# A graph network on one Trainium2 core: histogram on two engines, dense units redistributed over the ticks

**Trace summary.** One profiled execution on the slowest core, in us unless ns is written; L12 is line 12 of the kernel. 1 busy time (PEld: TensorE's weight loads), 2 busy tenths in 40 slices (PEclk: granted clock), 3 DMA queues, 4 the chain that ended last, 5 costly groups with the idle time before them and its releaser, 6 DMA issues. The chain is left out here.

```text
span 3794.1 us, 59515 instructions
## 1 busy us (share of the span) xinstructions
PE 3136.6 (83%) x15249; PEld 2229.6 (59%) x15249; DVE 3253.1 (86%) x8099; ACT 2255.5 (59%) x5539; POOL 2762.0 (73%) x2757
## 2 busy tenths in 40 slices
PE   5769969999979888888888888899899998766662
PEld 3432234444457777677777677777777777544552
DVE  7889957777779999889999899998899999998883
ACT  2210048888867666666666666666666666544452
POOL 7787767777757777577777577776676666777776
PEclk8679979999989999999999999999999999888886
DMA  6966668888856666566666566666555444333331
GB/s 97 127 82 74 78 146 244 239 239 243 238 140 162 150 154 154 145 148 153 153 151 151 139 152 152 151 158 151 140 135 133 133 132 131 104 117 115 112 109 54
DMA packets 714045, 548.80 MB, mean 145 GB/s; under 512 B 434422, under 2 KB 590673, under 8 KB 713711
## 3 DMA queue, kind: packets, MB, share of 16 engines
q1 hardware_dynamic: 625903, 444.35, 46.4%
q0 software_dynamic: 87808, 100.64, 13.7%
HBM read 328.56 MB, written 218.81 MB: 144 GB/s over the span
## 5 line engine op out<-in xcount | busy, mean ns | idle before, releaser
L593 POOL DMA_INDIRECT early<-table,src_row x1176 | 1177.0, 1001 | 499.0 <-issue 371.7
L803 PE MATMUL psum<-gate_w,early 128*128 128x256 f32 x3136 | 744.5, 380 | 0.0
L803 PEld LDWEIGHTS psum<-gate_w,early 128*128 128x128 f32 x3136 | 599.6, 191 | 119.6 <-issue 1.9
L820 PE MATMUL psum<-dense,gate_pair 128*128 128x256 f32 x1960 | 529.5, 393 | 168.4 <-ACT dense L966 168.4
L820 PEld LDWEIGHTS psum<-dense,gate_pair 128*128 128x128 f32 x1960 | 364.5, 193 | 257.4 <-ACT dense L966 209.8
L1357 DVE TENSOR_TENSOR_SCAN early<-early,psum 64x512 f32<-64x512 f32 x392 | 495.9, 1265 | 14.1 <-PE psum L790 12.4
L660 POOL DMA_INDIRECT out_dram<-msgb,rep_idx x392 | 413.9, 1056 | 127.6 <-issue 127.6
L593 POOL DMA_INDIRECT early<-xm,src_node x392 | 384.9, 982 | 147.3 <-issue 119.2
L593 POOL DMA_INDIRECT msgb<-x_dram,early x392 | 404.7, 1032 | 119.4 <-issue 119.4
L593 POOL DMA_INDIRECT early<-edge_rows,edge_idx x392 | 376.9, 961 | 132.3 <-issue 125.9
L827 PE MATMUL psum<-dense,gate_pair 128*128 128x256 f32 x980 | 334.8, 425 | 152.1 <-DVE dense L1400 150.1
(11 more groups left out here) (198 smaller groups left out, 6906.3 us busy)
## 6 DMA issues: line engine op xcount, KB each, us to landing
dense<-table SPq DMA_DIRECT2D x487, 128.0 KB
early<-run_mask SPq DMA_DIRECT2D x196, 256.0 KB
table<-early SPq DMA_DIRECT2D x147, 256.0 KB
early<-table SPq DMA_DIRECT2D x147, 256.0 KB
table<-dense SPq DMA_DIRECT2D x146, 256.0 KB, 4.0
table<-dense SPq DMA_DIRECT2D x292, 128.0 KB
xm<-dense SPq DMA_DIRECT2D x98, 260.0 KB, 4.5
early<-slot_x SPq DMA_DIRECT2D x98, 256.0 KB, 2.9
```

The lines of the kernel that those rows point to most:

```text
L593: pool.indirect_dma_start(out=o, out_offset=None, in_=rows, in_offset=bass.IndirectOffsetOnAxis(ap=idx, axis=0)).then_inc(s, 16)
L803: mm = nc.tensor.matmul(slot_gates[k % 2][:, u, :], X[k % 2][:, u * P:(u + 1) * P], gate_w[:, :], start=False, stop=(u == 3), skip_group_c ...
L820: mm = nc.tensor.matmul(bank[5][:, g * BW:(g + 1) * BW], gate_pair[:, g * P:(g + 1) * P], hTb[m % 3], start=True, stop=True)
```

**Starting point.**

- time, median of 3 runs: 3803.61 us (3796.07 to 3808.1)
- the profiled execution, its own time: 3795.85 us
- its span in the profile: 3794.1 us
- busy: TensorE / VectorE / ScalarE / GpSimd: 3136.6 / 3253.1 / 2255.5 / 2762.0 us
- histogram, about 282 to 480 us: VectorE busy of each 60 us: 56 to 57 us
- first stage, 550 to 1030 us: TensorE / ScalarE / VectorE busy: 445 / 415 / 339 of 480 us
- step 3, 2160 to 2640 us: TensorE / VectorE / GpSimd busy: 428 / 441 / 363 of 480 us
- step 4, 2900 to 3190 us: TensorE / VectorE / GpSimd busy: 267 / 276 / 195 of 290 us
- after the slots, 3250 to 3700 us: TensorE / VectorE / GpSimd busy: 291 / 405 / 346 of 450 us

**Reference program.**

```python
i, j = (edge_index[0], edge_index[1])            # src, dst
msg_base = jax.nn.relu(edge_attr @ W1.T + b1) @ W2.T + b2
for _ in range(4):
    msg = msg_base * h[j]
    agg = jax.ops.segment_sum(msg, i, num_segments=N)
    h = _gru_cell(agg, h, W_ih, b_ih, W_hh, b_hh)
return _layernorm(x + h)
```

**Patch.** It touches four places. The histogram counts with "less than" instead of "equal", so that neighbouring columns are subtracted afterwards: VectorE builds 294 of the 392 tiles (values 0 and 2, one column more), and ScalarE 98 (with Sign, values -1 and 1): 9 early and 89 beside VectorE. For that the columns are split ahead of the sort, and the passes of `mlp` move into the sort or ahead of the histogram. The first stage takes 59 units of step 2 instead of 49 (157 units in all instead of 147), so 470 dense units remain instead of 490; its stores of gathered rows and the ticks at which it takes edge rows are spread anew. In the loop of ticks no dense unit runs in the four ticks around the last slot of steps 1 to 3, and those of step 4 run in three of four ticks while slots run. A dense unit of step 4 leaves its last addition (n + z * (h - n)) to TensorE, which sums both terms and x in PSUM with a third product. Slot groups are normalized in pairs every 4 ticks instead of 3.

```diff
 LO = A_TILES * 8
+LO1 = LO + 1
 
 NEWTON_OPS = 10
 GALL = GROUPS * STEPS
@@ -55,25 +56,44 @@
 DENSE = 9800
 NYB = 10
 NOL = 4
-ROW_AT = 12
-ROW_STEP = 43
-XI_BEFORE = 47
-XI_UNIT = 5
+ROW_AT = 28
+ROW_STEP = 41
+XI_BEFORE = 40
+XI_AT = 0
+XI_STEP = 42
 PAUSE = 8
 NORM_AT = 402
 
 
+MLP_FIRST = 5
+MLP_TURNS = (0, 2, 0, 2, 0, 2, 1, 2, 1, 2, 1, 2, 2, 3, 0, 5, 0, 5, 0, 6, 0, 5, 0, 0)
+
+HIST_EARLY = 9
+HIST_DVE = (TILES - HIST_EARLY) * 10 // 13
+HIST_ACT = TILES - HIST_DVE
+
+
 def a_units():
 
-    units = [(1, 0), (1, 1), (1, 2), (2, 0)]
-    for j in range(4, A_TILES + 2, 2):
-        units += [(1, i) for i in (j - 1, j) if i < A_TILES] + [(2, j - 2)]
+    units, at, due, j = [], {}, [], 0
+    while j < A_TILES or due:
+        late = due and len(units) - at[due[0]] >= 3
+        if late and (units[-1][0] == 1 or len(units) - at[due[0]] >= 4 or j == A_TILES):
+            units.append((2, due.pop(0)))
+        elif j < A_TILES:
+            at[j] = len(units)
+            units.append((1, j))
+            if j % 5 not in (1, 3):
+                due.append(j)
+            j += 1
+        else:
+            units.append((2, due.pop(0)))
     return units
 
 
 def dense_units():
 
-    units = [(2, j) for j in range(B_TILES) if j // 2 % 2 == 1]
+    units = [(2, j) for j in range(B_TILES) if j // 2 % 5 in (1, 3)]
     return units + [(3, j) for j in range(B_TILES)] + [(4, j) for j in range(B_TILES)]
 
...
-        MLP_FIRST = 5
-        MLP_SORT = MLP_FIRST + sum(w for _, w in TURNS)
-        MLP_TILES = (TILES - 16) // (GROUPS + 1 - MLP_SORT)
-
+        assert len(TURNS) == len(MLP_TURNS)
+
+        LO_HALVES = ((0, LO // 2), (LO // 2, LO1 - LO // 2))
...
+        ENDS = [AT[2 * GROUPS * t - 1] + d for t in range(1, STEPS) for d in (-2, -1, 0, 1)]
+        UNIT_AT = [tick for tick in range(len(TICK)) if tick not in ENDS]
+        UNIT_AT = [tick for n, tick in enumerate(UNIT_AT) if n < NB or tick % 4 != 3]
+        UNIT_AT += range(len(TICK), len(TICK) + ND - len(UNIT_AT))
+        UNIT = {tick: m for m, tick in enumerate(UNIT_AT)}
+
+        def unit_at(tick):
+
+            return UNIT.get(tick)
+
+        def units_to(tick):
+
+            return sum(1 for at in UNIT_AT if at <= tick)
+
+        def norm_group_at(tick):
+
+            m = UNIT.get(tick)
+            return (m - NB) // 4 if m is not None and m >= NB and (m - NB) % 4 == 3 else None
...
-        DENSE_TICKS = ND + 12
-        TICKS = max(len(TICK) + 4, DENSE_TICKS, NORM_AT + 3 * PAIRS + 1)
+        DENSE_TICKS = UNIT_AT[-1] + 13
+        TICKS = max(len(TICK) + 4, DENSE_TICKS, NORM_AT + 4 * PAIRS + 1)
...
-                while xi_at < (i // 2 - 1 if i < MLP_SORT else 22 + 5 * (i - MLP_SORT) // 2):
+                while xi_at < i // 2 - 1:
...
-                if n >= XI_UNIT and xi_at < GROUPS:
+                if xi_at < GROUPS and n >= XI_AT + XI_STEP * (xi_at - XI_BEFORE) // 16:
...
+            def count_act(a):
+
+                pe.wait_ge(S["signs_ready"], a + 1)
+                for h, (at, cols) in enumerate(LO_HALVES):
+                    mm = nc.tensor.matmul(bank[6 + h][:, 0:cols], act_hi[a % 3], act_lo[a % 3][:, at:at + cols],
+                                          start=(a == 0), stop=(a == HIST_ACT - 1), skip_group_check=True)
+                mm.then_inc(S["signs_used"], 1)
+
+            def count_dve(d):
+
+                pe.wait_ge(S["ones_ready"], d + 1)
+                for h, (at, cols) in enumerate(LO_HALVES):
+                    mm = nc.tensor.matmul(bank[6 + h][:, 0:cols], one_hi[d % 4], one_lo[d % NOL][:, at:at + cols],
+                                          start=False, stop=False, skip_group_check=True)
+                mm.then_inc(S["ones_used"], 1)
+
+            done = counted = 0
+            while counted < HIST_EARLY:
+                count_act(counted)
+                counted += 1
...
-            for c in range(TILES):
-                pe.wait_ge(S["ones_ready"], c + 1)
-                for h in range(2):
-                    mm = nc.tensor.matmul(bank[6 + h][:, 0:LO // 2], one_hi[c % 4], one_lo[c % NOL][:, h * (LO // 2):(h + 1) * (LO // 2)],
-                                          start=(c == 0), stop=(c == TILES - 1), skip_group_check=True)
-                mm.then_inc(S["ones_used"], 1)
-                if c % MLP_TILES == MLP_TILES - 1 and done <= GROUPS:
-                    mlp(done)
-                    done += 1
             while done <= GROUPS:
                 mlp(done)
                 done += 1
+
+
+            for d in range(HIST_DVE):
+                count_dve(d)
+                if counted - HIST_EARLY < (d + 1) * (HIST_ACT - HIST_EARLY) // HIST_DVE:
+                    count_act(counted)
+                    counted += 1
+            assert counted == HIST_ACT
+
...
             def back_b(m):
-                pe.wait_ge(S["b_h"], m + 1)
+
+                if m < NB:
+                    pe.wait_ge(S["b_h"], m + 1)
+                else:
+                    pe.wait_ge(S["b_gated"], m + 1)
                 if m >= 1:
                     pe.wait_ge(S["b_rows"], m)
-                pe.wait_ge(S["b_turn_copied"], min(m + 4, ND))
+                pe.wait_ge(S["b_turn_copied"], units_to(UNIT_AT[m] + 3))
                 for a in range(2):
                     cols = slice(a * P, (a + 1) * P)
                     if m < NB:
                         mm = nc.tensor.transpose(bank[7][:, cols], Db[m % 3][:, cols], ident[:, :])
                     else:
-                        nc.tensor.matmul(bank[7][:, cols], Db[m % 3][:, cols], center_pair[:, :], start=True, stop=False)
-                        mm = nc.tensor.matmul(bank[7][:, cols], xTb[m % 4][:, cols], center_pair[:, :], start=False, stop=True)
+                        nc.tensor.matmul(bank[7][:, cols], Rb[m % 4][:, cols], center_pair[:, :], start=True, stop=False)
+                        nc.tensor.matmul(bank[7][:, cols], xTb[m % 4][:, cols], center_pair[:, :], start=False, stop=False)
+                        mm = nc.tensor.matmul(bank[7][:, cols], Db[m % 3][:, cols], center_pair[:, :], start=False, stop=True)
                 mm.then_inc(S["b_back"], 1)
...
+            def signs(a):
+
+                if a >= 3:
+                    act.wait_ge(S["signs_used"], a - 2)
+                nc.scalar.activation(act_sq[a % 2], iota_hi, ACT.Square, bias=hi_f[:, a:a + 1], scale=-1.0).then_inc(S["hi_squared"], 1)
+                nc.scalar.activation(act_lo[a % 3], iota_lo, ACT.Sign, bias=lo_f[:, a:a + 1], scale=-1.0)
+                act.wait_ge(S["hi_squared"], a + 1)
+                nc.scalar.activation(act_hi[a % 3], act_sq[a % 2], ACT.Relu, bias=ones_f[:, 0:1], scale=-1.0).then_inc(S["signs_ready"], 1)
...
-            for c in range(TILES):
-                if c >= NOL:
-                    dve.wait_ge(S["ones_used"], c - NOL + 1)
-                TS(one_hi[c % 4], iota_hi, hi_f[:, c:c + 1], None, ALU.is_equal)
-                TS(one_lo[c % NOL], iota_lo, lo_f[:, c:c + 1], None, ALU.is_equal).then_inc(S["ones_ready"], 1)
-                if c == 8:
+            for d in range(HIST_DVE):
+                c = HIST_ACT + d
+                if d >= NOL:
+                    dve.wait_ge(S["ones_used"], d - NOL + 1)
+                if d >= 1 and d % 2 == 0:
+
+                    dve.wait_ge(S["ones_ready"], d)
+                TS(one_hi[d % 4], iota_hi, hi_f[:, c:c + 1], None, ALU.is_equal)
+                TS(one_lo[d % NOL], iota_lo, lo_f[:, c:c + 1], 2.0, ALU.is_lt, ALU.mult).then_inc(S["ones_ready"], 1)
+                if d == 8:
...
-            HT = A_TILES // 2
-            dve.wait_ge(S["ones_used"], TILES)
-            for h in range(2):
-                nc.vector.tensor_reduce(s8[:, h * HT:(h + 1) * HT], v3(bank[6 + h][:, 0:LO // 2], HT), AX_X, ALU.add)
-                ins = copy(cnt_f[:, h * (LO // 2):(h + 1) * (LO // 2)], bank[6 + h][:, 0:LO // 2])
-            ins.then_inc(S["s8_ready"], 1)
-            c3, a3 = v3(cnt_f, A_TILES), v3(acc_f, A_TILES)
+
+            dve.wait_ge(S["ones_used"], HIST_DVE)
+            dve.wait_ge(S["signs_used"], HIST_ACT)
+            for h, (at, cols) in enumerate(LO_HALVES):
+                ins = TS(sum_f[:, at:at + cols], bank[6 + h][:, 0:cols], 0.5, None, ALU.mult)
+            mapped(ins)
+            TT(s8, v3(sum_f[:, 0:LO], A_TILES)[:, :, 0:1].rearrange("p t o -> p (t o)"),
+               v3(sum_f[:, 1:LO1], A_TILES)[:, :, GT - 1:GT].rearrange("p t o -> p (t o)"), ALU.subtract).then_inc(S["s8_ready"], 1)
+            mapped(TT(cnt_f, sum_f[:, 0:LO], sum_f[:, 1:LO1], ALU.subtract))
+            acc = acc_f[:, 0:LO]
+            c3, a3 = v3(cnt_f, A_TILES), v3(acc, A_TILES)
...
+                if m1 is not None:
+                    pre_b(m1)
+                if m2 is not None and m2 < NB:
+                    add_b(m2)
```

More of the change, by code:

```diff
@@ L199, in gnn_program @@
         map_f = carve(LO)
[L200 to L203, removed]
         one_hi = [carve(P, BF16) for b in range(4)]
```

(136 more changed lines are left out.)

68 lines of the change are left out of this document (27 added, 41 removed).

**Outcome.** Slower: a run takes 2.1% more time than it did.

The changed kernel takes 3881.59 us (median of 4 runs, 3865.09 to 3893.48) where the kernel before, now with a fourth run, takes 3799.84 us: a ratio of 1.0208, 95% interval 1.0169 to 1.0246. It is slower by about 82 us.

What follows compares the result with a forecast made beforehand. From 1067 us on, GpSimd's chain of indirect DMAs was taken to set the time. Ahead of step 1 -10, pauses -22, step 4 -60, tail +28 us: sum -64 us, about 3740 us, range 3695 to 3785 us.

Steps and rivals of the forecast that it cites:

- the first stage with ten more units: Before step 1: ten more units at 3.8 us each cost 38 us; no more stalling on last x gathers saves about 12.
- Everything ahead of step 1: Histogram and first stage, before 1067 us: savings and the cost of ten more units sum to -10 us.
- The pauses between the steps: GpSimd's three idle times: without dense units the last slots pass faster, 5, 5 and 12 us off, -22 us.
- Step 4: Slots of step 4: less dense work and no additions on VectorE, tick from 5.96 to about 5.3 us, -60 us.
- The tail: From the scatter on: 99 units remain instead of 74, 560 to 570 us instead of 542, +28 us.
- The forecast's unlikely case: Tail ticks stay at 5.3 us, dense tiles hold the scatter 647 us, about 3815 us; chances same 0.05, slower 0.08.
- 98 tiles less on VectorE: Histogram: 98 tiles go from VectorE to ScalarE, worth 48 us before the new wait takes some back.
- The new wait: Histogram on VectorE: a wait at every second tile, expected to take back about 15 of the 48 us.

**Why the kernel became slower where a gain was forecast.**

About 64 us less were forecast; 82 us more were measured. Two parts of the change make the loss: the first stage with ten more units (62 us as the only change of the kernel before) and the dense units of step 4 in only three of four ticks (60 us, with all else of the change kept). The forecast was a sum of four terms, and the profiles of the kernel before and of the changed kernel (69 us apart) show what became of each. Everything ahead of step 1 was to save 10 us and cost 7 (about 27 to 34 in the profiles of four variants with the same front part). The pauses between the steps were to save 22 us; from the start of step 1 to that of step 4, 3 us were saved. Step 4 was to save 60 us and saved 33. The tail, from the first scatter to the end, was to cost 28 us and cost 98. The tail is the step that failed most, and the first stage the next.

**The first stage with ten more units of step 2: 62 us, as the only change of the kernel before.** The forecast took it for 38 us, hidden by an earlier start. A unit did take 3.78 us (median pitch before and after), but three units of step 1 now follow each other at every fifth tile, and short waits come with that: in the profiles of the changed first stage 18 to 23 gaps of 4.4 to 7.9 us, 25 to 34 us over the usual pitch, where the stage before had one stop of 19 us at its start. In the kernel with this change alone, ScalarE waits 16 times behind the start of the stage, 17.2 us in all, for stores of dense tiles (`xm<-dense`), which it did not do before. Step 1, and with it GpSimd's whole chain, began at 1110.6 instead of 1066.6 us. The ten units, their new order and the new spacing of the stores were changed together in this run; what each costs was not measured.

The 20 units of 512 rows that the loop of ticks lost in return gave nothing back there, since in steps 1 to 3 the gathers of GpSimd (392 at 1.25 us, 490 us a step) set the time and not the dense units. It even lost: every unit of step 4, heavier by its normalization, began 20 ticks earlier, so that more of them ran beside the last slots of step 3. The last 20 of these slots had a pitch of 5.97 us instead of 5.66, and the idle time ahead of step 4 rose from 33.8 to 47.6 us. That second effect was not in the forecast at all; that the earlier units cause it follows from the schedule and was not tried by itself.

**Dense units of step 4 in three of four ticks: 60 us.** With units in every tick again, and all else of the change kept, the kernel took 3822.1 instead of 3881.6 us, and no wait for dense tiles was left. The direction had been seen: units pushed behind the slots, and a scatter that may not pass the dense tiles. Two sizes in the sum were wrong. The units left at the start of the scatter were put at 99 instead of 74; there were 105 instead of 83. And the tail was counted as about 122 ticks of 4.6 us; the 105 units took 5.60 us each, and 57 us followed the last. The forecast's unlikely case, ticks that stay at 5.3 us, gave 647 us for the tail, and 645 came; but that agreement is luck, as neither the count nor the length of its ticks was measured so (a unit took 5.83 us before).

An undisturbed unit took even less than the forecast 4.6 us: TensorE waits for ScalarE's copies and ScalarE for TensorE's products, a loop of 4.40 us, 0.45 us more than with two products (3.95), and 63 of the last 95 ticks have this length. The mean is made by the other ticks. Slot groups are normalized in pairs, now every 4 ticks, by a chain of short operations on VectorE that runs ahead of the one TensorE needs. In 22 of the 95 ticks TensorE waited for it, 1.8 us on average, and behind that wait TensorE's granted clock fell (in the tick shown, with 2.00 us of waiting, to 0.61, and to 0.72 in the next). These ticks took 7.88 us on average; 9 of the other 10 that were not short followed one of them and took 6.0 to 6.3 us. In 20 ticks the chain of the dense units, which are normalized in fours, fell into the same tick, as it now has the same period; with pairs every 3 ticks this happened 5 times. With units in every tick again, or with units around the last slots too, the two chains shared 1 tick. TensorE still waited 1.6 to 1.9 us for the chain of the slots, but such ticks took 7.2 and 7.0 us, and a unit 5.49 and 5.42 us. So most of the length over 4.40 us (some 92 of 126 us) comes with the slots' normalization and the lower clock behind it, and sharing the tick adds to it; the other 34 us are in the first eight ticks, beside the last slots. This is read from the traces; no run changed the spacing alone. With VectorE doing the addition again, the kernel took 3857.1 us, 24 us less.

The kernel before was near the edge of this wait, without one "SPq" wait to show it: its last dense unit began 63.4 us ahead of the end, while in the three kernels that wait several times for dense tiles 57 to 58 us follow the last unit. About 6 us were to spare.

**What gained, and how much.** The shared histogram alone gained 24 us (3772.9 us), but not by the route of the forecast, 98 tiles less on VectorE. The new wait took most of their time back (146 waits of 0.26 us, 38 us of 48), and the first stage stands until the gathers of x have come. These ended 21 us earlier (last one at 507.7 instead of 528.4 us), and the end of that stop moved by the same 21 us. Nearly all of it is the one gather that took 18.50 us in the kernel before: 18.54 us in the kernel with the changed first stage alone, which has the old histogram too, and under 1.9 us in each of the six kernels with the shared one. So the gain was partly luck.

With the front part changed, the free ticks around the last slots, TensorE's sum and the pairs every 4 ticks together gained 26 us (3848.0 to 3822.1 us), as long as step 4 ran in every tick. The forecast of 22 us less idle time between steps was too much: the three idle times fell from 24.1, 24.6 and 33.8 us to 21.9, 20.4 and 34.7 in the changed kernel, 5.5 us in all; with dense units around the last slots again they were 24.2, 23.7 and 39.5, so the free ticks are worth 10.5 us of idle time. Step 4 was to lose 60 us; its tick fell from 5.96 to 5.67 us, not to 5.3, and from its first gather to the first scatter it took 33 us less (544.3 instead of 577.5). With units in every tick again its tick stayed at 5.96 us, TensorE with its third product being the full engine now (246 of 250 us).

The account, as differences of successive kernels: -24 (histogram), +75 (first stage, on top of it; 62 by itself), -26 (the other three edits of the loop), +60 (three of four ticks). They lead from the kernel before to the changed one and so add up to the +82 us, but for the spread between measurements; the sum is no test of the causes.

Left open: why the histogram began 9 to 16 us earlier in the one profiled execution of the changed kernel than in other kernels with the same front part, and what held the gather of x. The pitch of a tail tick with and without the 4-tick spacing was not tried by itself either.

**What to carry to other kernels.**

Work that is moved out of a stage bounded by one engine must be priced at the place where it lands: here the receiving stages (the first stage, the tail) were on the path, and the giving one (the slots of steps 1 to 3) was not. Before taking load off the fullest engine, follow one unit through its engines in the timeline: if they hand it round in a loop, the loop sets the least pitch, and an operation moved from the engine outside the loop to one inside makes it longer (3.95 to 4.40 us). Then look at the lengths of single ticks and not at their mean: here 4.40 us in most and 7.88 in nearly every fourth, where a periodic job of another engine stood ahead of the work that the loop needs. A wait that shows zero can still be at its edge; compare what it guards (83 units x 5.83 us and 57 us, 541 us) with what hides it (547 us) before moving either.

**What the runs showed of the hardware.**

A `tensor_scalar` from f16 to bf16 with two operations over 785 columns took 0.42 us, as the one with one operation over 784 did (0.41 us): the odd count and the second operation together cost no more than 0.01 us. The Trainium skill ("VectorE: DVE Perf Modes", section "What auto-detection actually checks") lets a single source in SBUF take two elements at once where the outermost counts of source and destination are both even or equal; 785 against 785 agrees with that.

The wait of VectorE for its own earlier write cost more than the end of the instruction: two tiles took 1.25 us instead of 0.99, 0.26 us a wait, where the forecast had taken 15 us for 146 of them, 0.10 us each.

An indirect DMA of GpSimd can stand for long beside VectorE. In the kernel before, the gather of x that began at 263.07 us took 18.50 us instead of 0.95, while VectorE ran some 36 histogram tiles without a gap; the gather ended at 281.57 us, just after VectorE had come to its first pause there (281.45 to 282.67 us, waiting for TensorE). The two gathers just ahead of it and all those behind it in the histogram, beside the same kind of tiles, took at most 1.15 us. So the tiles alone do not hold a gather, and no run shows what did.

TensorE's granted clock, which has two levels (1.2 and 2.4 GHz), was at the lower one for a part of 19 of the 22 tail ticks of the changed kernel in which TensorE stood waiting for VectorE. At the lower level the four gate products of a unit took 2.07 us, at the higher one 1.13 us. With the two normalization chains in different ticks, this was so in 9 of 15 such ticks (units in every tick) and in 10 of 21 (units around the last slots too).
